# Full attention as one stream over its batches, and own places for rows without a token in two mixtures

## What was changed

Full attention: the loop over the batches becomes one list of units over all four. The Q, K, V units of the next batch, and its first two S units, stand between the units of this one. The 549 columns are cut at 275, so 275 + 275 (one column of padding, whose exponential is taken out of the sum again) instead of 512 + 37. The copy of a batch's columns by GpSimd is gone, the residual is added to h by GpSimd ahead of time, V and the transposed probabilities have two buffers, and the rotation works on both feature halves in one instruction.

Mixtures: a lane without a pair gets a row of its own behind the results in `s_y`, three VectorE steps compute it, and a scatter no longer waits for the landing of the one before.

```diff
@@ -669,6 +674,7 @@
+            nc.gpsimd.iota(spare_i[:], [[P, BLOCKS]], 2 * NT + 1, 1).then_inc(iota_done, 1)
...
                 pool.wait_ge(y_copied, n_shared + j + 1)
-                if j > 0:
-                    pool.wait_ge(y_stored[(j - 1) % RING], 16 * ((j - 1) // RING + 1))
+                if j == 0:
+                    pool.wait_ge(slots_ready, 1)
                 nc.gpsimd.indirect_dma_start(dram["s_y"], bass.IndirectOffsetOnAxis(
                     ap=routes.slot[:, j:j + 1], axis=0), y[j % RING][:], None).then_inc(y_stored[j % RING], 16)
...
             chain.step(v.tensor_copy(value[:], ps[:, S_BANK, 0:M]))
-            v.tensor_copy(routes.slot[:], value[:])
+            chain.step(v.tensor_scalar(slots[:], value[:], 0.0, None, ALU.is_equal))
+            chain.step(v.tensor_tensor(spare[:], spare[:], slots[:], ALU.mult))
+            chain.step(v.tensor_tensor(slots[:], spare[:], value[:], ALU.add))
             v.tensor_copy(routes.gate[:], ps[:, S_BANK, M:2 * M])
             chain.step(v.tensor_scalar(late[:], value[:], float(NT + 1), float(-NT), ALU.is_ge, ALU.mult))
             chain.step(v.scalar_tensor_tensor(value[:], value[:], -1.0, late[:], ALU.add, ALU.add))
             v.tensor_scalar(routes.token[:], value[:], 0.0, None, ALU.max).then_inc(routes_ready, 1)
+            v.tensor_copy(routes.slot[:], slots[:]).then_inc(slots_ready, 1)
...
+class AttentionTiles:
+    HALF = (S + 1) // 2
...
+        self.raw = sc.sb("raw", [P, 2, KD, wide])
+        self.rot = sc.sb("rot", [P, 2, KD, wide])
+        self.turned = sc.sb("turned", [P, KD, S])
+        self.v = sc.sb("v", [P, 2, n, D])
+        self.prob = sc.sb("prob", [P, 2, wide])
+        self.prob_t = sc.sb("prob_t", [P, 2, n, wide])
+        self.small = sc.sb("small", [P, n, 5])
+        self.out = sc.sb("out", [P, KD, wide])
...
-    cuts = [(0, 512), (512, S)]
+    HALF = AttentionTiles.HALF
+    cuts = ((0, HALF), (HALF, S))
...
-    units = [("Q", 0), ("Q", 1), ("K", 0), ("K", 1)] + [("V", t) for t in range(NTL)] \
-        + [("S", 0), ("S", 1)] + [x for t in range(2, NTL) for x in (("T", t - 2), ("S", t))] \
-        + [("T", NTL - 2), ("T", NTL - 1), ("O", 0), ("O", 1), ("Y", 0), ("Y", 1)]
...
+    units = [(kind, 0, t) for kind in "QK" for t in range(KD)] + [("V", 0, t) for t in range(NTL)] \
+        + [("S", 0, 0), ("S", 0, 1)]
+    for b in range(NB):
+        spare = [(kind, b + 1, t) for kind in "QK" for t in range(KD)] + [("V", b + 1, t) for t in range(NTL)]
+        ahead = [("S", b + 1, 0), ("S", b + 1, 1)]
+        if b + 1 == NB:
+            spare, ahead = [], []
+        for t in range(2, NTL):
+            units += spare[t - 2:t - 1] + [("T", b, t - 2), ("S", b, t)]
+        units += spare[3:4] + [("T", b, NTL - 2)] + spare[4:6] + [("T", b, NTL - 1)] + spare[6:8]
+        units += [("O", b, 0), ("O", b, 1)] + spare[8:] + ahead[0:1] + [("Y", b, 0)] + ahead[1:] + [("Y", b, 1)]
+    number = {u: n for n, u in enumerate(units)}
...
-            with nc.gpsimd.Fori(0, NB) as b:
-                pool.wait_ge(xb_used, b + 1)
-                nc.gpsimd.tensor_copy(xb[:], x[:, :, bass.ds(b * S, S)]).then_inc(xb_ready, 1)
...
+            po = nc.gpsimd
+            po.memset(a.x[:, :, NT:NT + 1], 0.0).then_inc(padded, 1)
+            po.memset(a.prob_t[:, :, :, S:S + 1], 0.0).then_inc(prob_padded, 1)
+            for b in range(NB):
+                for k in range(KD):
+                    at = slice(b * S, (b + 1) * S)
+                    po.tensor_tensor(g.h[:, k, at], g.h[:, k, at], g.xn[:, k, at], ALU.add).then_inc(residual, 1)
...
-                    if kind in "QK":
-                        col = (0 if kind == "Q" else D) + t * P
-                        for lo, hi in cuts:
-                            for k in range(KD):
-                                mm = nc.tensor.matmul(s[:, lo:hi], w[:, k, col:col + P], xb[:, k, lo:hi],
-                                                      start=(k == 0), stop=(k == KD - 1))
...
-                    elif kind == "T":
-                        start, rows = tiles[t]
-                        pe.wait_ge(prob_done, b * NTL + (t + 1))
-                        for j, (js, jr) in enumerate(tiles):
-                            mm = nc.tensor.transpose(s[0:jr, j * P:(j + 1) * P], prob[:, t % 2, js:js + jr],
-                                                     g.ident[:])
...
+            def project(u):
+                kind, b, t = u
+                if b == NB - 1:
+                    pe.wait_ge(padded, 1)
+                col = (0 if kind == "Q" else D) + t * P
+                for c in range(2):
+                    at = b * S + c * HALF
+                    for k in range(KD):
+                        mm = mm_(halves(u)[:, c, :], a.w[:, k, col:col + P], a.x[:, k, at:at + HALF],
+                                 start=(k == 0), stop=(k == KD - 1))
+                mm.then_inc(filled, 1)
...
+            def turn(u):
+                kind, b, t = u
+                rows = tiles[t][1]
+                pe.wait_ge(prob_done, b * NTL + t + 1)
+                for j, (js, jr) in enumerate(tiles):
+                    mm = nc.tensor.transpose(slot(u)[0:jr, j * P:j * P + rows],
+                                             a.prob[0:rows, (b * NTL + t) % 2, js:js + jr], g.ident[0:rows, 0:rows])
+                mm.then_inc(filled, 1)
...
+            for n, u in enumerate(units):
+                if n >= SLOTS:
+                    wait_taken(pe, units[n - SLOTS])
+                fill[u[0]](u)
...
-                cos, sin = rope[:, 0, :], rope[:, 1, :]
-                for c, name in enumerate("QK"):
-                    taker_wait(dve, b, units.index((name, 1)))
-                    a0, a1 = raw[:, c, 0, :], raw[:, c, 1, :]
-                    r0, r1 = rot[:, c, 0, :], rot[:, c, 1, :]
-                    ve.tensor_tensor(r0, a0, cos, ALU.mult)
-                    ve.tensor_tensor(r1, a1, cos, ALU.mult)
-                    chain.step(ve.tensor_tensor(tmp[:], a1, sin, ALU.mult))
-                    chain.step(ve.tensor_tensor(r0, r0, tmp[:], ALU.subtract))
-                    chain.step(ve.tensor_tensor(tmp[:], a0, sin, ALU.mult))
-                    chain.step(ve.tensor_tensor(r1, r1, tmp[:], ALU.add))
-                ve.tensor_copy(tmp[:, 0:1], rope[:, 0, 0:1]).then_inc(roped, 1)
-                dve.wait_ge(roped, b + 1)
...
-                    if kind == "S" and t >= 1 or kind == "T" and t == NTL - 1:
-                        p = t - 1 if kind == "S" else t
-                        rows = tiles[p][1]
-                        taker_wait(dve, b, units.index(("S", p)))
-                        chain.step(ve.reciprocal(small[0:rows, p, 2:3], small[0:rows, p, 1:2]))
-                        chain.step(ve.tensor_scalar(prob[0:rows, p % 2, :], prob[0:rows, p % 2, :],
-                                                    small[0:rows, p, 2:3], None, ALU.mult))
-                        ve.tensor_copy(tmp[:, 1:2], rope[:, 0, 0:1]).then_inc(prob_done, 1)
-                        dve.wait_ge(prob_done, b * NTL + (p + 1))
-                    if kind == "O":
-                        dve.wait_ge(filled, b * NU + (n + 1))
-                        ve.tensor_copy(o_sb[:, t, :], s[:, 0:S]).then_inc(dve_took, 1)
-                    if kind == "Y":
-                        at = bass.ds(b * S, S)
-                        dve.wait_ge(filled, b * NU + (n + 1))
-                        chain_y = ve.scalar_tensor_tensor(tmp[:], s[:, 0:S], vec[:, 3, t:t + 1], g.xn[:, t, at],
-                                                          ALU.add, ALU.add)
-                        chain_y.then_inc(dve_took, 1)
-                        taker_wait(dve, b, n)
-                        ve.tensor_tensor(g.h[:, t, at], g.h[:, t, at], tmp[:], ALU.add).then_inc(added, 1)
-                        dve.wait_ge(added, b * KD + (t + 1))
...
+            def rotate(b):
+                cos, sin = (a.rope[:, n:n + 1, :].to_broadcast([P, KD, S]) for n in range(2))
+                for c, kind in enumerate("QK"):
+                    wait_taken(dve, (kind, b, KD - 1))
+                    x, r = a.raw[:, c, :, 0:S], a.rot[:, c, :, 0:S]
+                    chain.step(ve.tensor_tensor(a.turned[:], x, sin, ALU.mult))
+                    chain.step(ve.tensor_tensor(r, x, cos, ALU.mult))
+                    first = ve.tensor_tensor(r[:, 0], r[:, 0], a.turned[:, 1], ALU.subtract)
+                    second = ve.tensor_tensor(r[:, 1], r[:, 1], a.turned[:, 0], ALU.add)
+                    if c == 0:
+                        first.then_inc(roped, 1)
+                        second.then_inc(roped, 1)
+                        dve.wait_ge(roped, 3 * b + 2)
+                    else:
+                        first.then_inc(own, 1)
+                        chain.n += 1
+                        chain.step(second)
+                ve.tensor_copy(a.rot[:, 1, :, S:S + 1], a.rot[:, 1, :, S - 1:S]).then_inc(roped, 1)
...
```

(202 more changed lines are left out.)

75 lines of the change are left out of this document (3 added, 72 removed).

## The computation

```python
def _L3_attn_ref(x, g_norm, w_qkv, b_qkv, w_proj, b_proj):
    residual = x
    h = exact_rmsnorm(x, g_norm)
    q, k, v = jnp.split(h @ w_qkv + b_qkv, 3, axis=-1)
    q = ternary_rope(q)   # t * cos + rotate_half(t) * sin, cos and sin rounded
    k = ternary_rope(k)
    scores = jnp.einsum('bsd,btd->bst', q, k) * scale
    attn = ternary_softmax(scores, axis=-1)
    o = jnp.einsum('bst,btd->bsd', attn, v)
    return o @ w_proj + b_proj + residual
```

## Where the time went without the edit

| what | value |
|---|---|
| median of three runs | 2958.31 us (2955.45 to 2960.87) |
| the profiled execution's own time | 2966.25 us |
| its span | 2964.4 us |
| PE busy | 2417.0 us, 82% |
| DVE busy | 1300.7 us, 44% |
| ACT busy | 826.3 us, 28% |
| POOL busy | 604.3 us, 20% |
| full attention, first to last load of weights for it | 2247.1 to 2497.9 us |
| scatters of the two mixtures, first to last | 1581.2 to 2931.0 us |

### One profiled run, no edit

How to read it: one execution, slowest core, us unless ns; L and a number is a source line. 1 busy time by engine, 2 the same in 40 slices (tenths; PEclk the granted TensorE clock), 3 DMA queues, 4 the chain that set the end, 5 groups by cost and what they waited for, 6 DMA issues and landing times. The chain is left out here.

```text
span 2964.4 us, 35684 instructions
## 1 busy us (share of the span) xinstructions
PE 2417.0 (82%) x12778; PEld 1646.5 (56%) x12778; DVE 1300.7 (44%) x2346; ACT 826.3 (28%) x1584; POOL 604.3 (20%) x742
## 2 busy tenths in 40 slices
PE   4999889577867796799888848999797887599995
PEld 3444344445545574798765535555565444466664
DVE  4777420456554473765341234545324343422222
ACT  1555421143211422433143213332232111122221
POOL 4011000423331253422015530000101000122222
PEclk7999889689887796799889958999786897599998
DMA  3000000100000303000112230000000001511113
GB/s 75 1 1 1 3 27 0 27 1 1 1 1 13 105 5 98 1 1 1 63 50 65 75 86 1 1 1 1 11 24 1 0 0 64 196 55 33 33 29 104
DMA packets 49148, 92.97 MB, mean 31 GB/s; under 512 B 18106, under 2 KB 33478, under 8 KB 47208
## 3 DMA queue, kind: packets, MB, share of 16 engines
q1 hardware_dynamic: 30016, 55.52, 5.8%
q0 software_dynamic: 15728, 26.42, 3.5%
q10 hardware_dynamic: 3256, 9.00, 1.0%
HBM read 68.13 MB, written 22.78 MB: 31 GB/s over the span
## 5 line engine op out<-in xcount | busy, mean ns | idle before, releaser
L593 PE MATMUL m_ps<-m_w,m_xt 128*128 (+1 forms) x744 | 294.0, 536 | 0.4 <-issue 0.4
L942 DVE TENSOR_TENSOR m_hid<-m_act_g,m_ps 128x229 f32<-128x229 f32 (+1 forms) x168 | 64.6, 384 | 387.9 <-ACT m_act_g L762 387.9
L627 PE MATMUL m_ps<-m_w,m_ht 114*128 (+2 forms) x744 | 182.2, 385 | 16.1 <-ACT m_y L783 15.8
L593 PEld LDWEIGHTS m_ps<-m_w,m_xt 128*128 128x128 f32 (+1 forms) x744 | 134.7, 192 | 101.9 <-issue 86.3
L3011 DVE TENSOR_REDUCE ta_mx<-ta_ps_s 128x2 f32<-128x1024 f32 x128 | 150.8, 1219 | 49.6 <-PE ta_ps_s L2854 49.5
L1734 PE MATMUL sb_ps<-sb_uh,s_abc 128*128 128x276 f32 x768 | 152.8, 296 | 5.9 <-POOL sb_ul L1840 5.9
L627 PEld LDWEIGHTS m_ps<-m_w,m_ht 114*128 114x128 f32 (+2 forms) x744 | 133.5, 190 | 38.0 <-issue 22.8
L699 POOL DMA_INDIRECT s_y<-m_y,m_slot x84 | 83.0, 988 | 331.6 <-ACT m_y L783 310.8
L2969 ACT ACTIVATE ta_pt<-ta_ps_s 128x1024 f32<-128x1024 f32 x128 | 124.6, 1023 | 67.2 <-PE ta_ps_s L2870 66.3
L1734 PEld LDWEIGHTS sb_ps<-sb_uh,s_abc 128*128 128x128 f32 x768 | 124.7, 192 | 7.2 <-POOL sb_ul L1840 3.9
L762 ACT ACTIVATE m_act_g<-m_ps 128x229 f32<-128x229 f32 (+2 forms) x186 | 65.7, 353 | 173.4 <-PE m_ps L593 173.4
(11 more groups left out here) (752 smaller groups left out, 5282.5 us busy)
## 6 DMA issues: line engine op xcount, KB each, us to landing
m_w<-in_m_w SPq DMA_DIRECT2D x8, 2144.0 KB, 9.1
m_w<-in_m_w SPq DMA_DIRECT2D x1, 5120.0 KB, 17.7
f_w<-in_f_w SPq DMA_DIRECT2D x27, 128.0 KB
tx_w<-in_L_txt_w SPq DMA_DIRECT2D x2, 1024.0 KB, 6.0
s_extra<-f_zero SPq DMA_DIRECT2D x1, 2016.0 KB
s_rows<-f_rows SPq DMA_DIRECT2D x2, 1008.0 KB
f_rows<-s_extra SPq DMA_DIRECT2D x1, 2016.0 KB
s_rows<-m_rows ACTq DMA_DIRECT2D x6, 336.0 KB
```

Source lines behind the costliest of these rows:

```text
L593: mm = nc.tensor.matmul(ps[0:n, u_bank(q, c), 0:2 * (f1 - f0)], xt[q % 2][:, k, 0:n], both[:, :, k, f0:f1], start=(k == 0), stop=(k == KD ...
L627: mm = nc.tensor.matmul(ps[0:n, Y_BANK, 0:D], ht[q % 2][0:FT[f], f, 0:n], of[0:FT[f], f * D:(f + 1) * D], start=(f == 0), stop=(f == NF - 1))
L942: v.tensor_tensor(hid[q % 2][:, f0:f1], act_g[q % len(act_g)][:, f0:f1], ps[:, u_bank(q, c), f1 - f0:2 * (f1 - f0)], ALU.mult).then_inc(hi ...
```

## Measured

Change in run time: -3.6%.

The kernel after took 2848.70 us (median, 2844.88 to 2857.95), the kernel before 2957.13 us beside it (2955.45 to 2960.87). The ratio is 0.9636, 95% interval 0.9610 to 0.9662: 108 us less. The forecast, 2872 us with a range of 2845 to 2898 us, holds it near its lower edge. The profiled execution has a span of 2843.1 us at a mean granted clock of 0.873, against 2964.4 us and 0.863.

A forecast was written before the change was run, and what follows sets the result against it. Bounds taken: TensorE's waits, small-matmul costs and 0.88 clock in attention; scatters waiting for landings in the first mixture. Attention 75 + mixtures 12 - routing 1 = 86 us less, giving 2872 us; range 2845 to 2898 us.

The forecast's parts named there:

- The idle time in attention: Full attention: next batch's projections fill TensorE's waits, removing 10 of 11.2 us in three batches, last unchanged: 30 us.
- The clock in attention: Full attention: with fewer pauses TensorE's clock rises from 0.88 to about 0.96, some 3.5 us a batch, 14 us.
- The columns: Full attention: 275-column matmuls cut projection slots 2.17 to 1.83 us, output slots 5.97 to 4.58 us; 28 us in all.
- The other slots: Projection slots of full attention: 2.17 us each would become 1.83 us with 275 columns.
- Attention as a sum: Full attention: 28 us columns, 30 us idle time, 14 us clock, 3 us lost tile copy and final additions: 75 us less.
- The mixtures: First mixture: without the landing wait, scatters 3.20 us apart follow TensorE's 2.7 us a block; 0.45 us on some 28 blocks, 12 us.
- The other two statements: Later mixture is ruled by its matmuls; three more VectorE steps in each routing add 1 us in all.
- The way to the other side: Attention: VectorE's strict slot order and ScalarE table reloads add over 20 us a batch; about 2970 us; chance of slower 0.02.

## Review

### Why the time fell by 108 us, and where the forecast of 86 us was right and wrong

**The main cause: the order of the units in full attention.** Full attention fell from 250.8 to 179.3 us, 71.5 us or two thirds of the gain, and 51.0 us of that go with the order. With the new code and only the order put back to batch after batch, the stage took 230.3 us and the kernel 2897.84 us (ratio 0.9783 to the kernel before, against 0.9636 for the whole change: 43 us). Of the 51.0 us, 36.0 are idle time of TensorE and 15.0 are longer busy time for the same 692 instructions, at a mean clock of 0.89 instead of 0.95. TensorE was idle for 11.6 of 54.6 us in each later batch there, mostly in waits of 1.91 us in front of transposes whose probabilities were still with ScalarE and VectorE. Projections of the next batch, 1.86 us each, now stand in those waits, and in the middle batches 0.1 of 39.33 us is idle. Of the other 20.5 us, cutting the columns at 275 gave 8 to 13 us. No run separates the rest (the rotation in fewer instructions, the second buffers, the copy that is gone).

**The second cause.** The first mixture's 42 scatters fell from 141.7 to 104.8 us, 36.9 us. The new mixtures with the old attention gave a ratio of 0.9889 (0.9861 to 0.9917), 33 us. With only the wait for the landing of the scatter before put back, the scatters took 137.8 us. So by the traces 33 of the 36.9 us are that wait; the kernel's time with it put back was 2877.68 us (ratio 0.9700 against 0.9636), only 19 us more, with a spread of 27 us among its runs. The wait made issue, landing and the next issue one chain of 3.2 us and more, ScalarE's four result buffers did not come free, and TensorE stood behind ScalarE. Without it a block takes 2.60 us, which is TensorE's own pace: the scatters keep it behind GpSimd's last gather, where GpSimd is idle for 1.6 us before each.

The Trainium skill, "DMA: Bandwidth & Descriptors", section "Anatomy of one DMA — SWDGE (gpsimd) path", says that most of a transfer's fixed cost of about 2 us is the receipt that the last write has landed. The median landing here, 2.4 us after the issue began, agrees; which part of it is the receipt no run here shows.

Point by point:

- **The idle time in attention: right.** The forecast took 30 us for it over three batches. The kernel with the order put back shows 11.6 us a batch, 35 us. All in all TensorE's idle time in the stage fell from 45.0 to 13.4 us, 31.6 us. The last batch, which the forecast left at its 11.2 us, kept 7.5 us, and 5.1 us stand at the start of the stage.
- **The clock in attention: right in kind, half in size.** It was 0.88 in a batch before, forecast as 0.96 with 14 us to gain, and is 1.00 in the middle batches. The gain was about 29 us: with the whole change but the columns cut at 512 as before, TensorE was busy for 176.5 us of the stage at a mean of 0.98, where the kernel before took 205.8 us at 0.87, and at full clock the slots of the two are equally long (2.17 us a projection, 5.97 and 5.98 us an output). With the new code and the old order the clock was 0.94, and the work of a batch took 43.00 instead of 39.21 us. The Trainium skill, "TensorE: Matmul & The Clock Gate", Part 1, says that the array runs at half clock after idling and at full clock while it is busy. The trace agrees for the busy side: no middle batch of the stream, which has no pauses, fell below 1.00, with either cut of the columns. Pauses did not always bring the lower level: the end of the last batch, with 7.4 to 7.5 us of them in both, ran at 0.88 in the profile of the whole change, where the clock fell to 0.50 from 2361.8 to 2370 us, right behind three waits of 1.9 us, and at 1.00 in that with columns cut at 512.
- **The columns: too large.** The forecast was 6.4 us a batch at full clock and 28 us in all. The step that failed is that an output slot would become 4.58 us: it took the 37-column matmuls for the whole cost, and the slot measures 5.37 us. The rest of its price is the tile of 37 rows, whose weights are loaded only 0.36 us after the load before has ended, 0.42 us more in each of the slot's two groups of five matmuls; it is paid in either cut. The other slots came out as forecast (1.86 for 1.83 us). In the stream the columns give 3.6 us a batch; with them put back alone the stage took 187.6 us against 179.3, and 177.5 in another profile of the same attention code. The ratio was 0.9670 against 0.9636, about 10 us, with intervals that overlap.
- **Attention as a sum: right, in part by luck.** 75 us were forecast and 71.5 measured. But of the two terms for busy time, 28 us for the columns and 14 us for the clock, the first came to about 11 us and the second to about 29: two errors that cancel, since TensorE's busy time fell by 39.9 us and 42 were forecast. Only the 30 us of idle time came as they stood. How much the columns would give in the old loop no run shows; the batch took 61.5 us there and 54.6 us in the same order with all of the new code.
- **The mixtures: the term that was mis-sized.** The forecast was "0.45 us on some 28 blocks", 12 us; measured are 0.90 us on 41 gaps, 36.9 us. The mechanism was right: without the wait TensorE sets the pace. It took the period before from two neighbouring scatters, 3.20 us, but the mean over all 41 gaps is 3.46, since six landings took 3.4 to 3.7 us instead of 2.4, and the gap behind each was over 4 us. It took the period after from TensorE's busy time in a stretch that was itself held up, 2.7 us a block and in effect 2.75, where 2.56 came. And it counted 28 blocks where all 41 gaps shrank. By parts: 41 times 0.26 for the period before is 10.7 us, 41 times 0.19 for the period after is 7.8 us, and 13 more gaps of 0.45 are 5.9 us, which with 12.6 makes 37 us. The other two statements held: the 42 scatters of the later mixture took 323.8 us before and 322.7 us after, and the longer routing cost nothing that shows: the stretch that holds it took 131.7 us before, and with the new mixtures 131.7 us at the same clock of 0.81 and up to 141.2 us at clocks down to 0.72.
- **The way to the other side did not come.** VectorE with six kinds of slot in strict order was to hold TensorE for 20 us a batch. It is busy for 21.33 of 39.33 us, its rotation of 8.3 us (2246.1 to 2254.4 us) lies beneath the output slots but for its first 1.8 us, and ScalarE reloads its table once in the stage instead of once per batch.

What stays open: why single landings take over 3 us instead of 2.4 (they do in every kernel here, with rows of their own too), why the wait put back cost 33 us in the traces and 19 us in the time, and why the clock in the same order of work was 0.88 in the kernel before and 0.94 with the new code and 275 + 275 columns, at the same 11 us of idle time a batch.

### What to carry to other kernels

A wait of one engine in each step of a pipeline can be filled with independent work of the next item, and on TensorE it paid twice here: the wait went, and the clock stayed at its upper level. Before costing a chain of waits that is to go, take its mean over the whole stage (first to last start, divided by the gaps) and not the period of two neighbours, and take the new period from the engine that will then be full, counted by its instructions and not by its busy time while it is held up. Let a transfer from a small ring wait for the one before only if the two can touch the same bytes; giving unused lanes places of their own removes that need.

### What the runs showed of the hardware

- An indirect scatter costs GpSimd 0.99 us and an indirect gather 0.97 us, with 0.30 us from one to the next; worked out from these, a pair every 2.56 us is the most it can issue, and every 2.60 us was seen. The landing of a scatter in the first mixture is 2.4 us after its start (median), at most 3.7 us before and 4.2 us after.
- When a scatter waits for the landing of the one before, its start follows 3.16 to 3.20 us after that one's start, 0.8 us more than the landing time of 2.4 us; behind landings of 3.4 to 3.7 us it followed after 4.15 to 4.49 us.
- The last scatters of the first mixture landed after 2.9 to 3.1 us and were 3.60 to 3.87 us apart when all lanes without a pair wrote one row; with a row for each lane and the same wait they landed after 2.4 us and were 3.16 us apart. That nearly all lanes of these last blocks have no pair is likely (984 of the 5376 lanes have none), but not shown.
- Weight loads of a 37-row tile between tiles of 128 rows, and the first load after them, start later than the others: 0.36 us pass before them with 275 columns, and 0.76 us with 512, where 0.24 us is the gap among equal tiles with 512.
- The same 174 or 175 instructions of a batch on TensorE: 54.6 us batch after batch, of which 43.0 us are busy at a clock of 0.94; 39.3 us in the stream without pauses, of which 39.2 us are busy at 1.00.
